# Attention values in two column halves, each behind a score group of the next step

## What was changed

The values of step n-1 no longer follow all scores of step n. Their first two column quarters follow the first score group and its two maxima, the last two follow the second. In the token attention this makes two matmuls of 256 columns out of each of 512, except at the first key tile of a group, where all 512 columns run in the first half. The fill matmul moves from ahead of the second score group to ahead of the first.

```diff
@@ both attentions
                 def scores(n, a):
-                    if a == 1:
+                    if a == 0:
                         fill_array(...)
@@ window attention
-                def values(i, n):
+                def values(i, n, half):
-                    if n % 4 == 0:
-                        pe.wait_ge(va_done, i * U + (u + 1))
-                    for a in range(2):
-                        pe.wait_ge(st_free[a], i * STEPS + (n + 2))
-                    pe.wait_ge(o_free, i * STEPS + (n + 1))
-                    for w in range(4):
+                    if half == 0:
+                        if n % 4 == 0:
+                            pe.wait_ge(va_done, i * U + (u + 1))
+                        for a in range(2):
+                            pe.wait_ge(st_free[a], i * STEPS + (n + 2))
+                        pe.wait_ge(o_free, i * STEPS + (n + 1))
+                    for w in (2 * half, 2 * half + 1):
...
-                    mm.then_inc(pv_done, 1)
+                    if half:
+                        mm.then_inc(pv_done, 1)
@@ token attention
-                def values(i, n, kind):
+                def values(i, n, kind, half):
...
+                    whole = kt == 0
+                    if whole and half:
+                        return
+                    at = slice(0, HALF) if whole else slice(2 * C * half, 2 * C * (half + 1))
                     for j in range(4):
-                        mm = nc.tensor.matmul(o_ps[32 * j:32 * j + 32, :], VA[:, g // 2 % 2, kt, j, :], PT[:, n % 2, j, :],
-                                              start=(kt == 0), stop=(kt == KT - 1))
-                    mm.then_inc(pv_done, 1)
+                        mm = nc.tensor.matmul(o_ps[32 * j:32 * j + 32, at], VA[:, g // 2 % 2, kt, j, :], PT[:, n % 2, j, at],
+                                              start=whole, stop=(kt == KT - 1 and half == 1))
+                    if whole or half:
+                        mm.then_inc(pv_done, 1)
@@ both attentions, in the loop over steps and the two pairs a
                             scores(n, a)
                             for j in pair:
                                 ahead(j)
+                            if n:
+                                values(i, n - 1, kind, a)
+                            elif kind != "first":
+                                values(i - 1, STEPS - 1, "mid", a)
                             if a:
                                 continue
                             if n % KT == TURN and (kind != "last" or g < G - 1):
                                 ... turn(use)
-                        if n:
-                            values(i, n - 1, kind)
-                        elif kind != "first":
-                            values(i - 1, STEPS - 1, "mid")
```

More of the change, by code:

```diff
@@ L610, in image @@
                                 ahead(j)
+                            if n:
+                                values(i, n - 1, a)
+                            elif kind != "first":
+                                values(i - 1, STEPS - 1, a)
                             if a:
@@ L618, in image @@
                                     turn(use)
-                        if n:
-                            values(i, n - 1)
-                        elif kind != "first":
-                            values(i - 1, STEPS - 1)
                 periods(pe, image)
-                values(LAST, STEPS - 1)
+                for half in range(2):
+                    values(LAST, STEPS - 1, half)
             @block.scalar
@@ L948, in scores @@
                     mm.then_inc(st_ready[a], 1)
-                def values(i, n, kind):
+                def values(i, n, kind, half):
                     g, kt = n // KT, n % KT
[L952 to L957, removed]
+                    if half == 0:
+                        if kt == 0:
+                            if g % 2 == 0:
+                                pe.wait_ge(va_done, i * K + (g // 2 + 1))
+                            pe.wait_ge(o_free, i * G + (g + 1))
+                        for a in range(2):
+                            pe.wait_ge(st_free[a], i * st_per(a) + (st_use(n, a, kind) + 2))
+                    whole = kt == 0
+                    if whole and half:
+                        return
+                    at = slice(0, HALF) if whole else slice(2 * C * half, 2 * C * (half + 1))
                     for j in range(4):
-                        mm = nc.tensor.matmul(o_ps[32 * j:32 * j + 32, :], VA[:, g // 2 % 2, kt, j, :], PT[:, n % 2, j, :],
-                                              start=(kt == 0), stop=(kt == KT - 1))
-                    mm.then_inc(pv_done, 1)
+                        mm = nc.tensor.matmul(o_ps[32 * j:32 * j + 32, at], VA[:, g // 2 % 2, kt, j, :], PT[:, n % 2, j, at],
+                                              start=whole, stop=(kt == KT - 1 and half == 1))
+                    if whole or half:
+                        mm.then_inc(pv_done, 1)
                 def project(i, use):
@@ L1016, in image @@
                                 turn(use)
-                        if n:
-                            values(i, n - 1, kind)
-                        elif kind != "first":
-                            values(i - 1, STEPS - 1, "mid")
                 periods(pe, image)
-                values(LAST, STEPS - 1, "mid")
+                for half in range(2):
+                    values(LAST, STEPS - 1, "mid", half)
                 project(LAST, st_per(0) - 1)
```

## What the kernel has to compute

```python
# layer 0: 8 heads, windows of 128 positions, two shifts, two kinds of strips
attn = softmax(einsum('whqc,whkc->whqk', qw, kw), axis=-1)
ow = einsum('whqk,whkc->whqc', attn, vw) + lw
# layer 2: 16 heads, all 1024 tokens of an image
attn = einsum('bhqd,bhkd->bhqk', q, k)
attn = softmax(attn, axis=-1)
out = einsum('bhqk,bhkd->bhqd', attn, v)
```

## Where the time went without the edit

| | us |
|---|---|
| median of three runs (lowest to highest) | 4029.73 (4028.17 to 4032.12) |
| span of the profiled execution | 4026.0 |
| PE busy | 3440.5 |
| DVE busy | 2489.7 |
| ACT busy | 1927.2 |
| DVE reductions of the token attention (L1073, 2048 of them): busy, idle before | 1276.9, 88.8 |
| DVE reductions of the window attention (L667, 512 of them): busy, idle before | 319.7, 118.3 |
| values of the token attention (L959, 4096 instructions): busy | 550.0 |
| values of the window attention (L571, 4096 instructions): busy | 163.6 |

### Its profile

How to read it: one execution, slowest core, us unless ns; L and a number is a source line. 1 busy time by engine, 2 the same in 40 slices (tenths; PEclk the granted TensorE clock), 3 DMA queues, 4 the chain that set the end, 5 groups by cost and what they waited for, 6 DMA issues and landing times. The chain is left out here.

```text
span 4026.0 us, 66483 instructions
## 1 busy us (share of the span) xinstructions
PE 3440.5 (85%) x24463; PEld 1530.3 (38%) x24463; DVE 2489.7 (62%) x4082; ACT 1927.2 (48%) x2321; POOL 860.5 (21%) x866
## 2 busy tenths in 40 slices
PE   6997887647599999999999998789878479999999
PEld 4664555424322222222222221633567334444444
DVE  3227767465489999998999995344486323333333
ACT  1214667512147777777777777334323223233322
POOL 0001333300000000000000000034200245555555
PEclk9997778778779999999999999789989589999999
DMA  4444555400500000000000000044101122222221
GB/s 144 125 126 103 115 118 119 88 1 2 180 18 16 21 21 21 22 20 21 15 26 21 16 21 6 17 138 150 53 0 43 33 81 85 84 87 85 84 84 47
DMA packets 137544, 247.17 MB, mean 61 GB/s; under 512 B 34808, under 2 KB 47264, under 8 KB 136800
## 3 DMA queue, kind: packets, MB, share of 16 engines
q1 hardware_dynamic: 137312, 243.98, 21.8%
HBM read 171.55 MB, written 56.62 MB: 57 GB/s over the span
## 5 line engine op out<-in xcount | busy, mean ns | idle before, releaser
L1073 DVE TENSOR_REDUCE mxv<-mx_ps 128x1 f32<-128x512 f32 x2048 | 1276.9, 683 | 88.8 <-PE mx_ps L932 70.6
L1048 ACT ACTIVATE PT<-st_ps 128x1024 f32<-128x1024 f32 x1024 | 997.1, 1022 | 297.3 <-PE st_ps L945 297.1
L932 PE MATMUL mx_ps<-KS,QS 24*128 24x512 f16 x2048 | 613.3, 394 | 114.0 <-DVE mxv L1073 96.6
L1921 DVE TENSOR_TENSOR u<-h_ps,s 128x512 f32<-128x512 f32 x352 | 243.5, 692 | 541.6 <-ACT s L1899 494.6
L959 PE MATMUL o_ps<-PT,VA 128*32 128x512 f32 x4096 | 550.0, 609 | 0.5 <-ACT PT L1048 0.5
L1951 POOL TENSOR_TENSOR hg<-u,gb 128x512 f32<-128x512 f32 x352 | 450.9, 1283 | 394.1 <-DVE u L1921 297.4
L1899 ACT ACTIVATE s<-h_ps 128x512 f32<-128x512 f32 x352 | 210.2, 597 | 587.3 <-PE h_ps L1875 587.3
L1883 PE MATMUL y_ps<-hg,m_w 128*128 128x512 f32 x704 | 361.4, 597 | 55.2 <-POOL hg L1951 55.1
L945 PE MATMUL st_ps<-QS,KS 26*128 26x512 f16 x2048 | 400.4, 387 | 9.2 <-ACT TX L1038 8.5
L667 DVE TENSOR_REDUCE mxv<-mx_ps 128x4 f32<-128x512 f32 x512 | 319.7, 683 | 118.3 <-PE mx_ps L542 113.8
L945 PEld LDWEIGHTS st_ps<-QS,KS 26*128 26x128 f16 x2048 | 96.5, 91 | 558.2 <-issue 479.7
(11 more groups left out here) (228 smaller groups left out, 4173.1 us busy)
## 6 DMA issues: line engine op xcount, KB each, us to landing
gb<-g SPq DMA_DIRECT2D x64, 512.0 KB, 3.7
gb<-g SPq DMA_DIRECT2D x16, 2048.0 KB
QK<-qk SPq DMA_DIRECT2D x128, 192.0 KB
qk<-hl SPq DMA_DIRECT2D x80, 256.0 KB, 3.3
RB<-d SPq DMA_DIRECT2D x48, 256.0 KB, 3.5
qk<-hl SPq DMA_DIRECT2D x64, 128.0 KB, 3.2
v<-vs SPq DMA_DIRECT2D x32, 256.0 KB
VS<-v SPq DMA_DIRECT2D x32, 256.0 KB, 3.1
```

Of the source, the lines that this page charges most:

```text
L932: nc.tensor.matmul(mx_ps[:, use % 3, :], rows(QS, g // 2, j, STACK)[:, t * C:(t + 1) * C], rows(KS, g // 2, j, STACK)[:, half * HALF:(half ...
L1048: nc.scalar.activation(PT[:, n % 2, 2 * a:2 * a + 2], st_ps[:, a], ACT.Exp, scale=1.0 / SHIFT ** 2).then_inc(st_free[a], 1)
L1073: nc.vector.tensor_reduce(mxv[:, g % 2, j, t, half:half + 1], mx_ps[:, slot], AX.X, ALU.max).then_inc(mx_free, 1)
```

## Measured

The kernel needs nearly the same time, 0.41% less.

The changed kernel takes 4011.9 us (median of nine runs, 4005.75 to 4024.25) against 4029.73 us for the kernel before (nine runs, 4019.19 to 4038.44). The ratio is 0.9959 with a 95% interval of 0.9945 to 0.9973: it is faster by 0.41%, some 16.5 us (the two medians are 17.8 us apart). The profiled execution of after has a span of 4007.3 us, that of before 4026.0 us.

What follows compares the result with a forecast made beforehand. It took a loop through the values to bound token attention and a nearly full ScalarE the window attention. Token 23 us less and window about 13 more gave 10 less: 4020 us, 8 times in 10 between 3980 and 4052.

Steps and rivals of the forecast that it cites:

- the loop through the values: Token attention: halving the values in the loop cuts it from 2.53 to about 2.43 us, 37 us less over 372 steps.
- the first key tile: Token attention: whole values wait for ScalarE's output copy and delay the second score group about 0.35 us, 62 times: 21 us more.
- the turn's step: Token attention: the steps with a turn give some 7 us back too.
- what bounds the window attention: Window attention: ScalarE is nearly full, with 1.95 us for two exponentials and 0.59 for the copy in every step.
- wait for the copy: Window attention: values wait for ScalarE's copy, some 2.7 us a step against 2.6, about 13 us more over 128 steps.
- slow case: Whole kernel: copy wait costs 0.3 us per window step (38 us), token loop gains only 0.03: about 4060 us.

## Review

### Why the prediction was right, and where its terms were off

The forecast was 4020 us with a range of 3980 to 4052, faster by 10 us. Measured were 4011.9 us, faster by some 16.5 (0.41%). Below, a step is one pass through an attention's inner loop; the old order is that of the kernel before, and the new order has the values in halves and the fill matmul in front.

**The main cause: the loop through the values, rightly seen.** The forecast held that VectorE, though its reductions look back to back, idles 0.13 us in every step of the token attention. A reduction frees the buffer of the fourth maximum, then follow the values and the next maximum, and the change puts only half of the values there. It gave 2.43 us for a step, and the trace has 2.42 against 2.53. The path adds up. In the kernel before it starts at a step's first maximum:

```profile
1608.72 0.39 PE L932 MATMUL mx_ps<-KS,QS 24*128 24x512 f16 x2
```

The fourth one, which waits for the first one's buffer, is issued 1.20 us later (1609.92), the values 0.32 after it, and the next step's maxima 1.00 after them: 2.52. With half of the values (0.57) and the fill (0.32) in place of the 1.00 it is 2.41; with whole values and the fill, 2.84. Two runs show it. With the change in the token attention alone, the kernel took 3995.5 us (ratio 0.9896, 0.9869 to 0.9923), and that stage fell from 1363.4 to 1329.6 us. With nothing but the fill matmul moved onto the same path, values whole and TensorE's work unchanged, the median step grew to 2.85 us and the stage by 151.5.

**A term mis-sized: the first key tile.** The first of a group's eight steps of values keeps all 512 columns in one half. The forecast charged 0.35 us, 62 times, for these whole values, which wait behind the first score group for ScalarE's copy: 21 us. The distances between the first exponentials of successive steps show it (medians of images 2 to 7, read off ScalarE's starts; step 3 has the turn, the transposition of the maxima):

| step of eight | 0 | 1 | 2 | 3 | 4 to 7 |
|---|---|---|---|---|---|
| before | 2.72 | 2.40 | 2.53 | 3.12 | 2.53 |
| after | 2.49 | 2.37 | 2.76 | 3.02 | 2.42 |

The delay is there, 0.23 us, and shows in the exponentials of step 2 (14 us in all), but step 0, with ScalarE's copy, gives the same 0.23 back. With the 0.03 of step 1, the three together are about even. What gains is the turn's step (0.10 x 62 = 6 us) and four steps of eight, not six (0.105 x 248 = 26 us), and 0.03 a group for the first three (2 us): 34 us, where the forecast had 37 + 7 - 21 = 23. So two terms were off and partly cancelled: the shorter loop gave 34 us, not 44, and the 21 us set against it came to nothing.

**The step that failed: what bounds the window attention.** The forecast took ScalarE for its bound, with steps of 2.6 us, and charged 13 us for values that wait for ScalarE's copy. The size was near, by luck: the new order costs 16.5 us there (466.9 against 450.4), and with the window change alone the kernel took 4044.6 us (ratio 1.0033, 1.0013 to 1.0053). The reason was wrong. In the kernel before, a step took 3.5 us on average (447.9 over 128), and ScalarE, the fourth count in this view of a stretch, was busy for 264.06 of 380 us:

```profile
410.00:790.00 380.00, 305.88 (x6849) 200.66 (x6841) 260.17 (x438) 264.06 (x320) 142.37 (x159) 0.82 0.53 110
```

Once in eight steps TensorE stands still until a transfer brings the rows of maxima. Rows of SyncE and, ten us later, of TensorE in the timeline of the changed kernel tell the chain:

```profile
685.58 0.40 SPq L484 DMA_DIRECT2D d<-RD  x1
689.85 1.26 SPq L488 DMA_DIRECT2D RB<-d  x2
691.15 1.71 SPq L453 DMA_DIRECT2D QK<-qk  x4
692.90 1.22 SPq L461 DMA_DIRECT2D QK<-mT  x2
...
702.87 0.10 PEld L368 LDWEIGHTS st_ps<-QK,ident 128*128 128x128 f16 x1 [8.10 <-DMA QK<-mT]
702.87 0.61 PE L368 MATMUL st_ps<-QK,ident 128*128 128x512 f16 x1 [7.83 <-DMA QK<-mT]
703.41 0.13 PEld L558 LDWEIGHTS st_ps<-QK 26*128 26x128 f16 x4 [0.44 <-issue]
```

SyncE stores the reciprocals (L484) and can issue the two loads that spread them (L488) only 4.3 us later, when the store is back. Then it issues the queries and keys, and last the rows. It is busy with the rows for 1.22 us, and the unit that needs them starts 10 us after their issue. That an issue row holds no data movement is what the Trainium skill says in "Perfetto Trace Analysis", section "Summary: the profiler window per engine type". The trace agrees: 1.22 us against 10.

This chain sets the length of eight steps, nearly whatever the engines do within them. The table has the distances between first exponentials (means of images 2 to 7; in the old order of three traces, in the new order of two):

| eight steps, us | seven steps | the step with the wait | together |
|---|---|---|---|
| old order | 22.35, 22.48, 21.99 | 6.93, 7.25, 7.33 | 29.28, 29.73, 29.32 |
| new order | 20.58, 20.41 | 9.52, 9.48 | 30.10, 29.89 |
| new order, fill behind | 23.39 | 6.01 | 29.40 |

The new order shortens seven steps by 1.8 us, and the wait takes all of it and some 0.56 more. The fill, which now stands behind the wait, accounts for that. There the clock is low, as the view of stretches says of the changed kernel. Its columns are the stretch, its length, busy us (and instructions) of PE, PEld, DVE, ACT and POOL, then the granted clock, the share of the DMA engines and GB/s:

```profile
703.00:707.00 4.00, 4.00 (x66) 2.05 (x65) 2.58 (x4) 2.33 (x3) 2.41 (x5) 0.50 0.79 141
690.00:694.00 4.00, 3.51 (x98) 2.11 (x97) 3.79 (x7) 3.87 (x6) 0.00 (x0) 1.00 0.33 92
```

A granted clock of 0.50 is the lower of the two levels, 1.2 GHz. The fill takes 0.61 us there in the row above, and the scores start 0.54 us after it; where the clock is granted in full it takes 0.39. With the fill put back ahead of the second score group, eight steps take 29.40 us, as in the old order, though the seven steps are longer, and the stage takes 457.7 us. The Trainium skill says in "TensorE: Matmul & The Clock Gate", section "What's actually happening", that the low clock is the default and activity releases it. The trace agrees as far as it shows that behind a wait of 8 us the clock is low.

The rest of the 16.5 us lies in the last image. From its first exponential to the end of its last, it takes 45.5, 45.6 and 49.1 us in the old order, 57.6 and 53.3 in the new one, and 53.9 in the new one with the fill put back: this part of the loss is not the fill's place. Part of it is the very wait for the copy that the forecast charged everywhere. In the last eight steps, which have no maxima, ScalarE's rows before run without a gap:

```profile
777.34 0.59 ACT L636 COPY OR<-o_ps 128x512 f32<-128x512 f32 x1
777.81 1.97 ACT L643 ACTIVATE PT<-st_ps 128x1024 f32<-128x1024 f32 x2
779.63 0.63 ACT L636 COPY OR<-o_ps 128x512 f32<-128x512 f32 x1
```

and with the window change alone:

```profile
796.52 0.58 ACT L640 COPY OR<-o_ps 128x512 f32<-128x512 f32 x1
796.99 1.04 ACT L647 ACTIVATE PT<-st_ps 128x1024 f32<-128x1024 f32 x1
798.26 1.02 ACT L647 ACTIVATE PT<-st_ps 128x1024 f32<-128x1024 f32 x1 [0.23 <-PE st_ps L558]
799.18 0.58 ACT L640 COPY OR<-o_ps 128x512 f32<-128x512 f32 x1
```

A step grows from 2.29 to 2.66 us: copy, then half of the values, then the second scores, then the second exponential. So the loop is real and its forecast size, 2.7, was right. The kernel with the fill put back confirms it, as there the fill stands in this loop too:

```profile
790.81 0.65 PE L573 MATMUL o_ps<-PT,VA 128*32 128x128 f32 x16 [0.79 <-ACT OR L640]
791.38 0.39 PE L368 MATMUL st_ps<-QK,ident 128*128 128x512 f16 x1
791.71 0.40 PE L558 MATMUL st_ps<-QK 26*128 26x128 f16 x8
792.14 1.02 ACT L647 ACTIVATE PT<-st_ps 128x1024 f32<-128x1024 f32 x1 [0.55 <-PE st_ps L558]
```

Its last steps take 2.98 us, 0.32 more than 2.66. TensorE waits for ScalarE's copy in the steps with maxima too (55 times and 19.6 us in the changed kernel), but these steps are no longer than in the old order, as the table shows. Only in the last 8 of 128 did this wait make a step longer. These 8 steps are 3 us. How the rest of the last image's loss divides stays open: its first unit alone takes 12.4 to 17.6 us in traces of the old order, and the last steps of the changed kernel ran at a granted clock of 0.50 (795 to 806 us), 3.64 us each.

That transfers bound the stage was tried by moving the store and the spread loads behind the next rows. The engines' instructions stayed the same, and the stage went from 450.4 to 503.7 us, because the wait moved to the turn (TensorE stood still there for 9.38 us in one such step). With the wait there, the new order made the stage 19.9 us shorter (483.8) instead of 16.5 longer.

**The sum.** Token attention 33.5 us shorter in the two traces (forecast 23), window attention 21.5 longer in them and 16.5 on average (forecast 13): 12 to 17 us gained, against 16.5 measured. The kernels with one change each add up to more, some 25 us (36.9 less 12.2); the intervals of the ratios leave room for the difference. That the forecast came within 7 us of this owes something to luck: it was 10 us short of the gain and 3 to 8 short of the loss, and the two errors partly cancel. Its slow case, given as about 4060 us, does not add up either: 38 us more for the copy, 21 more for the first key tile and 13 less from the loop and the turns make some 4076.

### What to carry to other kernels

An engine whose reductions follow each other at 0.63 us may still be waiting: compare the distance inside a step (0.60) with the mean, and if they differ, walk the loop of buffers that closes once a step and ask which work stands in it. Before reordering within a stage, find what its longest regular wait is for. If a chain of transfers sets the period, shorter steps give nothing, and one instruction placed just behind the wait costs its full time, here at half the clock. A change made in two stages at once should be measured in each alone: here, by the traces, one gave 34 us and the other took 16.5. Without its half in the window attention, the kernel took 3995.5 us instead of 4011.9.

### What the runs showed of the hardware beyond that

Two halves of 256 columns cost little more than one run of 512. The values of a step took 1.00 us whole (start to the next start) and 0.57 a half, so the split costs 0.14 us, though the number of instructions doubles.

In the window attention, the store that SyncE waits for comes back now sooner, now later, mostly after some 2.6 or some 4 us. In the traces of before and after it took over 3.6 us nine times out of 32, from its issue to the issue of the spread loads. In each of the nine a 16 KB packet of the instruction queue had begun within 2.3 us of the store's issue; among the other 23 that was so in five. The Trainium skill says in "DMA: Bandwidth & Descriptors", section "Queues, rings and completion order", that a DMA engine serves its queues in turn, a packet at a time. The long stores agree with it, but such a packet does not suffice: in the two kernels with the store issued behind the rows, one had begun in 13 of 32 cases, and none of the 32 took over 2.9 us. So the cause is argued and not shown.
